# Cross attention on eight cores: transposes before or after the split into high and low fp16

## The chip, the cores and the metric

The kernel runs on the 8 cores of one Trainium2 chip. Each core takes 16 of the 128 batch rows and computes the whole layer for them; the cores exchange nothing. The metric is the device time of the slowest core in microseconds (us). TensorE is PE in the profile, VectorE DVE, ScalarE ACT, GpSimd POOL, SyncE SP.

## The reference

Three blocks in a row, each `x = x + block(layernorm(x))`: cross attention, causal self attention, and a feed-forward block with experts. The change lies in the first. For each batch row, with x of 32x256 and ctx of 257x256:

```python
q = (layernorm(x) @ Wq + bq)      # 16 heads of 128
k = (ctx @ Wk + bk)               # 4 heads of 128, each used by 4 heads of q
v = (ctx @ Wv + bv)
q, k = rmsnorm(q) * qn_w, rmsnorm(k) * kn_w
p = softmax(q @ k.T / sqrt(128) + mask)
x = x + (p @ v) @ Wo
```

Inputs and outputs are fp32. The kernel keeps that precision by carrying each matmul operand as a pair of fp16 numbers, high = fp16(a) and low = fp16(a - high), and by three fp16 matmuls for each product.

## The kernel before, in words

Cross attention takes the batch rows j = 0 to 15 in steps. Four steps i = 0 to 3 make a tile t of 128 rows of x (4 batch rows of 32), so j = 4t + i. A step works on three batch rows at once: it projects K and V of row j, computes scores and softmax of row j - 1, and turns P and sums P times V for row j - 2. Some steps have more to do: i = 0 turns Q of its tile (and the normed x, X, of the next), i = 1 projects Q of the next tile, i = 2 squares it and applies Wo to the last tile (W), i = 3 norms it. "Turn" is a transpose on TensorE against an identity into PSUM. The steps with j < 10 also split one piece of streamed weights.

The order of the work is written out by hand: each engine has its own list for a step, and it works through that list in order. A semaphore wait in the list holds everything behind it on that engine. The lists that matter here:

- TensorE: P turn (L774, called for P0, P1, Pe), K1 projection, K turn, V0 projection, scores (L829), V1 projection, the sum P times V (L845), W in i = 2, Q projections in i = 1, the K0 projection of row j + 1 (L782), in i = 0 the Q and X turns. K and V are projected in two halves of 128 context positions (K0, K1, V0, V1). Projections take turns in two PSUM banks: K0 of the next row goes where V0 was, so it starts when VectorE has read V0 (L564).
- VectorE: bias on K0 and K1 (L620, `k_b`), the small copy of Pe, copy of the turned K to SBUF (L643), four times scores to `s_n` with the row minimum (L654), K norm (`k_n`, L661), `1/sum` and `p_scl` (L668, L670), low part of V0 (L564), streamed piece (L131), low part of V1, low part of P (L696, four of 128x257), in i = 0 the copies of the turned Q and X, and last the low part of the sum (L750).
- ScalarE: high part of the context row j + 2 (`c_hl`, L458) at the start of the step, copies of the turned P (L483), eight squares of K with their sums (L442), high part of V0 (L448), streamed piece (L125), four exponentials (L506), high part of V1, high parts of P (L522) and K (L527), high part of the sum (L542).
- GpSimd: low part of the context row j + 2 (L376, waits for its high part `c_hi`), in i = 2 the first half of the Q weighting (L325), `k_ms` (L388) and `k_r = k_ms**-0.5` (L390), in i = 2 the second half of the Q weighting, in i = 3 the Q norm in two halves (L331), in i = 0 the low parts of Q (L338), low part of K (L409), in i = 0 of X, and the last column of P (L418).

`k_n` on VectorE waits for `k_r`. The context rows are loaded by SyncE into two buffers, and their fp16 pairs lie in three.

Of the kernel before, what the change touches and what calls it, by code (L numbers as in the profile page):

```python
# [8 lines left out]
F32 = mybir.dt.float32  # L9
# [124 lines left out]
def cross_attention(nc, io, sb_x, w, stream, tiles):  # L134
# [5 lines left out]
    with ExitStack() as ctx:  # L140
        sb = lambda name, shape, dt=F32: ctx.enter_context(nc.sbuf_tensor(name, shape, dt))
        sem = lambda name: ctx.enter_context(nc.semaphore(name))
        bank_t = [ctx.enter_context(nc.psum_tensor(f"turn{n}", [P, 1024], F16)) for n in range(3)]
# [12 lines left out]
        k_hl = sb("k_hl", [P, 2, KT, XKV * XD], F16)  # L156
# [5 lines left out]
        p_f = sb("p_f", [P, XKV, SE])  # L162
# [3 lines left out]
        late = sb("late", [P, 2 * XKV * SE + 2 * XKV * KT * P + 2 * XH * P], F16)  # L166
        cut = lambda at, n: late[:, at:at + n]
        p_hl = cut(0, 2 * XKV * SE).rearrange("p (l k e) -> p l k e", l=2, k=XKV)
        pT = cut(2 * XKV * SE, 2 * XKV * KT * P).rearrange("p (k l c n) -> p k l c n", k=XKV, l=2, c=KT)
        oT = cut(2 * XKV * (SE + KT * P), 2 * XH * P).rearrange("p (l h n) -> p l h n", l=2, h=XH)  # L170
# [6 lines left out]
        n_hl = sb("n_hl", [P, 2, HID], F16)  # L177
# [5 lines left out]
        q_hl = sb("q_hl", [P, 2, XH * XD], F16)  # L183
        q_sq = q_hl[:].rearrange("p l n -> p (l n)").bitcast(F32)
# [132 lines left out]
        def _(pool):  # L317
            by_head = lambda ap, half: ap[:, half * XH // 2 * XD:(half + 1) * XH // 2 * XD].rearrange("p (h d) -> p h d", h=XH // 2)

            def weigh_q(t, half):  # L320

                pool.wait_ge(m_read, projs.emptied(t, 1, f"Q{2 * half + 1}"))
                pool.wait_ge(weighed, 1)
                wait(pool, q_nd, 2 * (t + 1))
                pool.tensor_tensor(by_head(q_w, half), by_head(q_b, half), w["wqk"][:].unsqueeze(1).broadcast_to([P, XH // 2, XD]),  # L325
                                   ALU.mult).then_inc(q_wd, 1)
# [7 lines left out]
            def low_q(t, half):  # L334

                at = slice(half * XH // 2 * XD, (half + 1) * XH // 2 * XD)
                pool.wait_ge(q_hi, 2 * t + half + 1)
                pool.tensor_tensor(q_hl[:, 1, at], q_w[:, at], q_hl[:, 0, at], ALU.subtract).then_inc(q_lo, 1)  # L338

            pool.memset(w["ident"][:], 0.0).then_inc(setup, 1)  # L340
            pool.wait_ge(setup, 1)
            pool.affine_select(out=w["ident"][:], in_=w["ident"][:], compare_op=ALU.not_equal, fill=1.0, base=0,
                               pattern=[[-1, P]], channel_multiplier=1).then_inc(setup, 1)
            pool.memset(w["minus_half"][:], -0.5).then_inc(setup, 1)
            pool.wait_ge(setup, 3)

            def tile(t):
                for i in range(BT):
# [43 lines left out]
                    if i == 0 and has_tile(t):  # L392
                        low_q(t, 0)

# [9 lines left out]
                    if i == 0 and has_tile(t):  # L404
                        low_q(t, 1)
# [5 lines left out]
                    if i == 0 and has_norm(t + 1):  # L411
                        pool.wait_ge(n_hi, t + 2)
                        pool.tensor_tensor(n_hl[:, 1], n_x[:], n_hl[:, 0], ALU.subtract).then_inc(n_lo, 1)

                    if has(j - 1):
                        wait(pool, p_lo, j)
                        for r, part in enumerate((0, 1, 0)):
                            ins = pool.tensor_copy(p_end[:, 0:XKV * XR].rearrange("p (k r) -> p k r", k=XKV)[:, :, r], p_hl[:, part, :, LAST])  # L418
                        ins.then_inc(p_ends, 1)
# [3 lines left out]
        def _(act):  # L423
            def high_q(t, half):

                at = slice(half * XH // 2 * XD, (half + 1) * XH // 2 * XD)
                act.wait_ge(q_nd, 2 * t + half + 1)
                act.activation(q_hl[:, 0, at], q_w[:, at], ACT.Copy).then_inc(q_hi, 1)

            def square_q(t, half):  # L430
# [3 lines left out]
                if has_tile(t):  # L434
                    act.wait_ge(t_fill, turns.filled(t, 0, "Q3"))
# [13 lines left out]

            def tile(t):  # L450
                for i in range(BT):
                    j = row(t, i)

                    if has(j + 2):
                        act.wait_ge(ctx_loaded[i % 2], 16 * (2 * t + i // 2 + 2))
                        if has(j + 2 - C_RING):
                            act.wait_ge(m_fill, projs.filled(*step_before(t, i), "V1"))
# [18 lines left out]
                    if i == 0 and has_tile(t):  # L476
                        high_q(t, 0)
# [1421 lines left out]
```

## Time and profile before

| | us |
|---|---|
| median of 3 runs | 628.44 (626.3 to 629.96) |
| span of the profiled execution, slowest core (core 1) | 634.2 |
| spans of the other cores in that execution | 616.7 to 633.8 |
| busy: TensorE, VectorE | 458.0, 440.6 |
| busy: ScalarE, GpSimd | 328.7, 291.9 |

The profile names no other time of the profiled execution than its span, from the first to the last instruction. All rows are of core 1. Cross attention fills the span up to 384 us; its last P turn starts at 367.24 us. In a timeline row the numbers are start and duration in us, and the brackets at its end are the idle time before it and who ended that.

### The profile page before, as it was taken

The numbers are of one execution on the slowest core, as the hardware profiler recorded it, in microseconds if no ns is written. First come the engines' busy times: TensorE is split into PE (matmuls) and PEld (weight loads), VectorE is DVE, ScalarE is ACT, GpSimd is POOL, SyncE is SP. The second block draws the span as 40 slices with busy tenths as digits, with TensorE's granted clock in tenths as the row PEclk, the third lists the DMA queues.
The fourth block names the chain that finished last, engine by engine and source line by source line (L and its number), as shares of the span: only waits on it lengthen the run. The fifth ranks groups of instructions, "written<-read, shape, count | busy, mean of one in ns | idle before, by whom it ended". The sixth has DMA issues, their size and how long they took to land. (4 is left out here: it accounts for less than half of the span.)

```text
span 634.2 us, 9417 instructions; the slowest of 8 cores (616.7 to 634.2 us)
## 1 busy us (share of the span) xinstructions
PE 458.0 (72%) x3400; PEld 269.4 (42%) x3400; DVE 440.6 (69%) x777; ACT 328.7 (52%) x794; POOL 291.9 (46%) x263
## 2 busy tenths in 40 slices
PE   2247696568986788877989776465877665599995
PEld 1113353344563454634656453243544444344432
DVE  3387868797687986786866543889999994364222
ACT  3334567747575674566665521456565554224440
POOL 4378437463454724475422104676565553104421
PEclk9587999789896888878889659689898866568886
DMA  8631111011101002000000004312221110000000
GB/s 207 210 65 53 51 52 49 3 52 52 51 19 34 19 1 101 2 19 2 2 7 2 1 1 112 93 43 71 71 71 49 42 37 20 9 1 1 1 1 33
DMA packets 24223, 27.07 MB, mean 43 GB/s; under 512 B 2672, under 2 KB 19792, under 8 KB 23904
## 3 DMA queue, kind: packets, MB, share of 16 engines
q1 hardware_dynamic: 24176, 26.46, 15.1%
q8 instruction: 27, 0.44, 0.3%
q14 instruction: 20, 0.16, 0.1%
HBM read 24.65 MB, written 1.80 MB: 42 GB/s over the span
## 5 line engine op out<-in xcount | busy, mean ns | idle before, releaser
L782 PE MATMUL proj<-wkv_hl,c_hl 128*128 128x512 f16 x384 | 106.1, 419 | 25.5 <-DVE v_hl L564 21.2
L782 PEld LDWEIGHTS proj<-wkv_hl,c_hl 128*128 128x128 f16 x384 | 37.0, 104 | 68.6 <-issue 38.8
L483 ACT ACTIVATE late<-turn 128x1024 f16<-128x1024 f16 x32 | 31.0, 1021 | 64.1 <-PE turn L774 64.1
L409 POOL TENSOR_TENSOR k_hl<-k_n,k_hl 128x1024 f16<-128x1024 f32 x16 | 37.2, 2324 | 58.6 <-ACT k_hl L527 58.6
L696 DVE SCALAR_TENSOR_TENSOR late<-p_f,p_scl,late 128x257 f16<-128x257 f32 x64 | 55.6, 931 | 5.3 <-ACT late L522 5.3
L782 PE MATMUL proj<-wq_hl,nT 128*128 128x512 f16 x96 | 30.9, 487 | 24.7 <-DVE a_rot_q L744 20.8
L1307 PE MATMUL a_proj<-a_wqkv,nT 128*128 128x512 f16 x144 | 37.5, 406 | 11.1 <-DVE nT L1260 5.4
L442 ACT ACTIVATE k_sq<-k_b 128x128 f16<-128x128 f32 x128 | 37.6, 301 | 11.7 <-DVE k_b L620 11.7
L661 DVE TENSOR_TENSOR k_n<-k_b,k_r 128x1024 f32<-128x1024 f32 x16 | 38.4, 2398 | 5.3 <-POOL k_r L390 5.0
L1527 POOL TENSOR_TENSOR m_h<-m_hf,m_h 128x512 f16<-128x512 f32 (+1 forms) x18 | 21.0, 1181 | 43.2 <-ACT m_h L1556 43.2
L620 DVE SCALAR_TENSOR_TENSOR k_b<-proj,biases 128x512 f32<-128x512 f32 x32 | 21.7, 685 | 26.2 <-PE proj L782 26.0
L522 ACT ACTIVATE late<-p_f,p_scl 128x257 f16<-128x257 f32 x64 | 27.3, 500 | 24.1 <-issue 16.5
L774 PE MATMUL turn<-ident,late 128*128 128x128 f16 x256 | 22.7, 259 | 21.3 <-DVE late L696 20.6
L654 DVE CUSTOM_DVE_ANT_0 s_n<-score,mask_all 128x257 f32<-128x257 f32 x64 | 25.0, 424 | 16.3 <-PE score L829 16.0
L1655 DVE TENSOR_TENSOR m_hf<-m_up,m_sg 128x512 f32<-128x512 f32 (+1 forms) x18 | 12.2, 688 | 34.7 <-PE m_up L1729 19.2
L845 PE MATMUL sum<-late,v_hl 128*128 128x128 f16 x384 | 34.3, 229 | 1.0 <-ACT late L483 1.0
L506 ACT ACTIVATE p_f<-s_n,s_min 128x257 f32<-128x257 f32 x64 | 31.7, 497 | 5.8 <-DVE s_min L654 5.7
L829 PE MATMUL score<-kT,qT 128*128 128x257 f16 x192 | 28.4, 285 | 7.3 <-DVE s_min L654 4.6
L1054 POOL TENSOR_TENSOR a_s<-a_s,a_pscl 128x512 f32<-128x512 f32 x8 | 9.1, 1140 | 51.3 <-DVE a_pscl L1251 51.3
L774 PEld LDWEIGHTS turn<-ident,late 128*128 128x128 f16 x256 | 19.8, 118 | 27.0 <-DVE late L696 24.3
L1328 PE MATMUL a_proj<-a_wo,a_oT 128*128 128x256 f16 x192 | 30.7, 334 | 0.7 <-DVE a_oT L1214 0.7
L388 POOL TENSOR_SCALAR k_ms<-k_ss 128x8 f32<-128x8 f32 x16 | 3.1, 197 | 56.8 <-ACT k_sq L442 56.2
(235 smaller groups left out, 1209.0 us busy)
## 6 DMA issues: line engine op xcount, KB each, us to landing
c_in<-in_ctx SPq DMA_DIRECT2D x16, 256.0 KB, 3.3
w_stage<-in_a_Wqkv SPq DMA_DIRECT2D x6, 512.0 KB, 5.0
w_stage<-in_Wq SPq DMA_DIRECT2D x4, 512.0 KB, 8.0
w_stage<-in_Wo SPq DMA_DIRECT2D x4, 512.0 KB, 4.9
w_stage<-in_a_Wo SPq DMA_DIRECT2D x4, 512.0 KB, 6.7
a_v<-v_rows SPq DMA_DIRECT2D x32, 64.0 KB, 2.1
biases<-in_bq SPq DMA_DIRECT2D x1, 1024.0 KB, 11.2
biases<-in_a_b SPq DMA_DIRECT2D x1, 1024.0 KB, 6.3
```

The source lines that it names most:

```text
L409: pool.tensor_tensor(k_hl[:, 1], k_n[:], k_hl[:, 0], ALU.subtract).then_inc(k_lo, 1)
L442: act.activation(k_sq[:, c, k * XD:(k + 1) * XD], k_b[:, c, k * XD:(k + 1) * XD], ACT.Square, accum_out=k_ss[:, c * XKV + k:c * XKV + k + ...
L483: act.activation(pT[:, 2 * half:2 * half + 2].rearrange("p k l c n -> p (k l c n)"), bank_t[turns.bank(t, i, f"P{half}")][:], ACT.Copy).th ...
L506: ins = act.activation(p_f[:, k, :], s_n[:, k, :], ACT.Exp, bias=s_min[:, k:k + 1], scale=-1.0, accum_out=p_sum[:, k:k + 1])
L661: dve.tensor_tensor(k_n[:].rearrange("p c (k d) -> p (c k) d", k=XKV), k_b[:].rearrange("p c (k d) -> p (c k) d", k=XKV), k_r[:].unsqueeze ...
L696: ins = dve.scalar_tensor_tensor(out=p_hl[:, 1, k, :], in0=p_f[:, k, :], scalar=p_scl[:, k:k + 1], in1=p_hl[:, 0, k, :], op0=ALU.mult, op1 ...
L774: ins = pe.transpose(out[0:part.shape[-1], n * m:(n + 1) * m], part, ident[0:m, 0:m])
L782: ins = pe.matmul(out[0:a.shape[-1], 0:b.shape[-1]], a, b, start=(n == 0), stop=(n == len(terms) - 1))
L829: ins = pe.matmul(bank_s[k % 2][:], qT[:, x, k, b].rearrange("p g s -> p (g s)"), kT[(i - 1) % 2][:, y, k, :], start=(n == 0), stop=(n == 2))
L845: pe.matmul(bank_o[:, k, :], v_hl[b][:, x, c, k * XD:(k + 1) * XD], pT[:, k, y, c, :], start=(c == 0 and n == 0), stop=False)
L1307: ins = pe.matmul(out[:, 0:b.shape[-1]], a, b, start=(n == 0), stop=(n == len(terms) - 1))
L1328: ins = pe.matmul(bank_m[projs.bank(t, 0, "W")][:, 0:HID], oT[u % 2][:, a, n, g].rearrange("p b s -> p (b s)"), w["Wo"][:, b, (half(u) * U ...
```

## The change

P, K, Q and the normed x are turned as fp32, and each is split into high and low when it is read out of PSUM: ScalarE writes the high part (`high_turned`), VectorE subtracts it (`low_turned`). The high and low parts that were made ahead of the transposes are gone from ScalarE, GpSimd and VectorE. P is scaled by one VectorE `tensor_tensor` of 128x1028 in fp32; `p_f` has two buffers. The PSUM banks of the turns hold 512 fp32 columns (two heads of P, one half of K, four heads of Q), so each takes 4 transposes of fp32 in place of 8 of fp16. The low parts of P stand ahead of the second K bias on VectorE, and the high part of the context row j + 2 stands after the high part of V1 on ScalarE; on GpSimd the low part of that row stands where it stood. The streamed piece follows the exponentials on ScalarE.

```diff
-        bank_t = [ctx.enter_context(nc.psum_tensor(f"turn{n}", [P, 1024], F16)) for n in range(3)]
+        bank_t = [ctx.enter_context(nc.psum_tensor(f"turn{n}", [P, 512], F32)) for n in range(3)]
@@ gpsimd
-            def low_q(t, half):
...
-                    if has(j):
-                        pool.wait_ge(k_hi, j + 1)
-                        pool.tensor_tensor(k_hl[:, 1], k_n[:], k_hl[:, 0], ALU.subtract).then_inc(k_lo, 1)
...
                     if has(j - 1):
-                        wait(pool, p_lo, j)
-                        for r, part in enumerate((0, 1, 0)):
...
+                        pool.wait_ge(p_nd, j)
+                        if has(j - 2):
+                            pool.wait_ge(t_fill, turns.filled(t, i, "Pe"))
+                        pool.tensor_copy(ends[:, :, 2], p_f[:, :, LAST])
+                        pool.tensor_copy(ends[:, :, 0], p_f[:, :, LAST]).then_inc(p_end_hi, 1)
+                        pool.wait_ge(p_end_hi, j)
+                        pool.tensor_tensor(ends[:, :, 1], p_f[:, :, LAST], ends[:, :, 0], ALU.subtract).then_inc(p_ends, 1)
@@ scalar
+            def high_turned(t, i, name, out, src):
+
+                act.wait_ge(t_fill, turns.filled(t, i, name))
+                return act.activation(out, src(bank_t[turns.bank(t, i, name)][:]), ACT.Copy)
+
             def tile(t):
...
-                    if has(j + 2):
-                        act.wait_ge(ctx_loaded[i % 2], 16 * (2 * t + i // 2 + 2))
...
-                        act.activation(c_hl[(j + 2) % C_RING][:, 0], c_in[i % 2][:], ACT.Copy).then_inc(c_hi, 1)
...
                     if has(j):
                         wait(act, k_msd, j)
                         square_k(t, i, 0)
 
+                    if has(j - 1):
+                        wait(act, s_fill, XKV * (j - 2))
+                        for c in range(KT):
+                            high_turned(t, i, f"K{c}", kT[(i - 1) % 2][:, 0, :, c * P:(c + 1) * P],
+                                        lambda bank: bank.rearrange("p (k n) -> p k n", k=XKV)).then_inc(kT_hi, 1)
+
                     if has(j):
                         square_k(t, i, 1)
...
+                    if has(j) and j < STREAM_ROWS:
+                        stream.high(act, 6 + j)
+
                     if has(j):
                         high_v(t, i, 1)
 
+                    if has(j + 2):
+                        act.wait_ge(ctx_loaded[i % 2], 16 * (2 * t + i // 2 + 2))
+                        if has(j + 2 - C_RING):
+                            act.wait_ge(m_fill, projs.filled(*step_before(t, i), "V1"))
+                        act.activation(c_hl[(j + 2) % C_RING][:, 0], c_in[i % 2][:], ACT.Copy).then_inc(c_hi, 1)
+
...
-                    if has(j - 1):
-                        wait(act, t_fill, turns.filled(t, i, "Pe") if has(j - 2) else 0)
...
-                            ins = act.activation(p_hl[:, 0, k, :], p_f[:, k, :], ACT.Copy, scale=p_scl[:, k:k + 1])
-                        ins.then_inc(p_hi, 1)
-
-                    if has(j):
-                        act.wait_ge(k_nd, j + 1)
-                        act.activation(k_hl[:, 0], k_n[:], ACT.Copy).then_inc(k_hi, 1)
@@ vector
+            def low_turned(t, i, name, high_sem, count, out, high, src):
+
+                dve.wait_ge(high_sem, count)
+                dve.tensor_tensor(out, src(bank_t[turns.bank(t, i, name)][:]), high, ALU.subtract).then_inc(t_read, 1)
...
                         dve.tensor_scalar(p_scl[:], p_inv[:], PS, None, ALU.mult).then_inc(p_scd, 1)
+                        p_f = p_fs[(j - 1) % 2]
+                        dve.wait_ge(p_scd, j)
+                        dve.tensor_tensor(p_f[:], p_f[:], p_scl[:].unsqueeze(2).broadcast_to([P, XKV, SE]), ALU.mult).then_inc(p_nd, 1)
...
-                    if has(j - 1):
-                        dve.wait_ge(p_hi, j)
-                        for k in range(XKV):
-                            ins = dve.scalar_tensor_tensor(out=p_hl[:, 1, k, :], in0=p_f[:, k, :], scalar=p_scl[:, k:k + 1],
-                                                           in1=p_hl[:, 0, k, :], op0=ALU.mult, op1=ALU.subtract)
-                        ins.then_inc(p_lo, 1)
@@ tensor
-                        pe.wait_ge(p_lo, j - 1)
+                        pe.wait_ge(p_nd, j - 1)
                         for half in range(2):
-                            turn(t, i, f"P{half}", [p_hl[:, l, k, c * P:(c + 1) * P] for k in (2 * half, 2 * half + 1) for l in range(2) for c in range(KT)])
+                            turn(t, i, f"P{half}", [p_fs[j % 2][:, k, c * P:(c + 1) * P] for k in (2 * half, 2 * half + 1) for c in range(KT)])
...
-                        pe.wait_ge(k_lo, j)
+                        pe.wait_ge(k_nd, j)
                         for c in range(KT):
-                            turn(t, i, f"K{c}", [k_hl[:, l, c, k * XD:(k + 1) * XD] for l in range(2) for k in range(XKV)])
+                            turn(t, i, f"K{c}", [k_n[:, c, k * XD:(k + 1) * XD] for k in range(XKV)])
```

Q and X are turned and read in the same way. Around these lines, unchanged, GpSimd's list of a step keeps this order:

```python
if has(j + 2):
    pool.wait_ge(c_hi, j + 3)
    pool.tensor_tensor(c_hl[(j + 2) % C_RING][:, 1], ...)        # L376
...
if has(j):
    pool.tensor_scalar(k_ms[:], ...)                             # L388
    pool.tensor_tensor(k_r[:], k_ms[:], ..., ALU.pow)            # L390
```

The identity is made in fp32 at the start and copied to fp16, and the feed-forward block uses the same fp32 identity.

## Rows read from the trace of the kernel before

**Rows 1.** The page: the span, and two groups of its section 5

```profile
span 634.2 us, 9417 instructions; the slowest of 8 cores (616.7 to 634.2 us)
...
L409 POOL TENSOR_TENSOR k_hl<-k_n,k_hl 128x1024 f16<-128x1024 f32 x16 | 37.2, 2324 | 58.6 <-ACT k_hl L527 58.6
L696 DVE SCALAR_TENSOR_TENSOR late<-p_f,p_scl,late 128x257 f16<-128x257 f32 x64 | 55.6, 931 | 5.3 <-ACT late L522 5.3
```

**Rows 2.** Busy time, granted clock of single steps, start to start of the P turns

```profile
82.68:99.12 16.44, 11.44 (x98) 6.78 (x96) 13.49 (x24) 13.73 (x38) 6.44 (x4) 1.00 0.01 2
...
163.96:182.66 18.70, 16.67 (x146) 11.50 (x145) 15.55 (x27) 13.84 (x38) 6.88 (x7) 1.00 0.02 4
182.66:200.48 17.82, 11.79 (x98) 6.77 (x96) 16.24 (x27) 12.78 (x37) 12.97 (x8) 0.88 0.18 46
200.48:224.56 24.08, 18.70 (x133) 11.65 (x134) 19.33 (x35) 13.33 (x38) 13.95 (x17) 0.78 0.04 13
224.56:246.38 21.82, 19.24 (x122) 10.31 (x123) 15.87 (x32) 12.02 (x36) 8.09 (x9) 0.86 0.00 1
...
306.94:321.11 14.17, 11.52 (x97) 6.77 (x97) 11.80 (x27) 10.67 (x34) 4.12 (x4) 1.00 0.03 8
```

**Rows 3.** Timeline of VectorE, 160 to 206 us: start, us, engine, line

```profile
171.06 3.28 DVE L661 TENSOR_TENSOR k_n<-k_b,k_r 128x1024 f32<-128x1024 f32 x1
...
189.96 2.90 DVE L661 TENSOR_TENSOR k_n<-k_b,k_r 128x1024 f32<-128x1024 f32 x1
...
192.99 1.66 DVE L670 TENSOR_SCALAR p_scl<-p_inv 128x4 f32<-128x4 f32 x1
...
196.89 3.54 DVE L696 SCALAR_TENSOR_TENSOR late<-p_f,p_scl,late 128x257 f16<-128x257 f32 x4
```

**Rows 4.** Timeline of GpSimd, 160 to 206 us

```profile
186.77 1.16 POOL L376 TENSOR_TENSOR c_hl<-c_in,c_hl 128x512 f16<-128x512 f32 x1
188.01 0.20 POOL L388 TENSOR_SCALAR k_ms<-k_ss 128x8 f32<-128x8 f32 x1
188.29 1.64 POOL L390 TENSOR_TENSOR k_r<-k_ms,minus_half 128x8 f32<-128x8 f32 x1
189.89 4.73 POOL L331 TENSOR_TENSOR a_rot_q<-a_rot_q,q_r 128x1024 f32<-128x1024 f32 x2
```

**Rows 5.** Timeline of ScalarE, 160 to 206 us

```profile
169.35 1.05 ACT L125 ACTIVATE a_wqkv<-w_stage 128x1024 f16<-128x1024 f32 x1
...
181.35 0.62 ACT L458 ACTIVATE c_hl<-c_in 128x512 f16<-128x512 f32 x1
```

**Rows 6.** Timeline of ScalarE, 320 to 400 us

```profile
348.27 0.60 ACT L448 ACTIVATE v_hl<-proj 128x512 f16<-128x512 f32 x1
```

**Rows 7.** Timeline of VectorE, 320 to 400 us

```profile
347.32 1.22 DVE L661 TENSOR_TENSOR k_n<-k_b,k_r 128x1024 f32<-128x1024 f32 x1
...
348.74 1.28 DVE L564 SCALAR_TENSOR_TENSOR v_hl<-proj,v_hl 128x512 f16<-128x512 f32 x2
```

**Rows 8.** Timeline of TensorE, 320 to 400 us

```profile
340.23 1.06 PE L774 MATMUL turn<-ident,late 128*128 128x128 f16 x16
...
344.94 0.84 PE L829 MATMUL score<-kT,qT 128*128 128x257 f16 x6
...
354.26 1.89 PE L774 MATMUL turn<-ident,late 128*128 128x128 f16 x16 [3.74 <-DVE late L696]
```

**Rows 9.** Timeline of TensorE, 160 to 206 us

```profile
175.36 5.40 PE L782 MATMUL proj<-wo_hl,late 128*128 128x256 f16 x48 [1.11 <-DVE v_hl L564]
181.37 1.45 PE L782 MATMUL proj<-wkv_hl,c_hl 128*128 128x512 f16 x6 [0.61 <-DVE x_all L704]
182.66 1.06 PE L774 MATMUL turn<-ident,late 128*128 128x128 f16 x16
```

**Rows 10.** Timeline of TensorE, 0 to 66 us

```profile
47.42 5.30 PE L782 MATMUL proj<-wkv_hl,c_hl 128*128 128x512 f16 x12 [0.23 <-DVE k_b L620]
```

**Rows 11.** Timeline of TensorE, 569 to 572 us: transposes of fp32

```profile
569.92 1.23 PE L1750 MATMUL m_down<-m_ident,m_wide_share 128*128 128x128 f32 x8
```

More of the change, by code:

```diff
@@ L161, in cross_attention @@
         s_min = sb("s_min", [P, XKV])
-        p_f = sb("p_f", [P, XKV, SE])
+        p_fs = [sb(f"p_f{n}", [P, XKV, SE]) for n in range(2)]
+        p_f = p_fs[0]
         p_sum = sb("p_sum", [P, XKV])
@@ L495, in tile @@
                         high_v(t, i, 0)
-                        if j < STREAM_ROWS:
-                            stream.high(act, 6 + j)
-                    if i == 0 and has_tile(t):
-                        high_q(t, 1)
                     if has(j - 1):
-                        wait(act, p_lo, j - 1)
+                        if has(j - 3):
+                            act.wait_ge(t_fill, turns.filled(*step_before(t, i), "Pe"))
                         for k in range(XKV):
                             act.wait_ge(s_read, XKV * (j - 1) + k + 1)
-                            ins = act.activation(p_f[:, k, :], s_n[:, k, :], ACT.Exp, bias=s_min[:, k:k + 1], scale=-1.0,
+                            ins = act.activation(p_fs[(j - 1) % 2][:, k, :], s_n[:, k, :], ACT.Exp, bias=s_min[:, k:k + 1], scale=-1.0,
@@ L543, in tile @@
                                        scale=1 / PS).then_inc(o_hi, 1)
+                    if i == 0 and has_tile(t):
+                        wait(act, s_fill, XKV * BT * t)
+                        for k in range(XKV):
+                            high_turned(t, i, f"Q{k}", qT[:, 0, k], lambda bank: bank.rearrange("p (g b s) -> p b g s", g=XG, b=BT)).then_inc(qT_hi, 1)
+                    if i == 0 and has_norm(t + 1):
+                        if has_tile(t):
+                            act.wait_ge(m_fill, projs.filled(t - 1, 1, "Q3"))
+                        high_turned(t, i, "X", nT[:, 0].rearrange("p d n -> p (d n)"), lambda bank: bank[:, 0:DK * P]).then_inc(nT_hi, 1)
                     if t == -1 and i == 0:
@@ L595, in read_last_keys @@
                 dve.tensor_copy(kT_last.rearrange("p l k b -> p (l k b)"),
-                                bank_t[turns.bank(0, 0, "E")][:, 0:2 * XKV * rows]).then_inc(t_read, 1)
+                                bank_t[turns.bank(0, 0, "E")][:].bitcast(F16)[:, 0:2 * XKV * rows]).then_inc(t_read, 1)
             def tile(t):
@@ L617, in tile @@
                         wait(dve, k_sqd, KT * XKV * j)
[L618 to L621 removed]
+                        bias_k(t, i, 0)
                     if has(j - 2):
                         wait(dve, o_fill, j - 2)
[L625 removed]
+                        for half in range(2):
+                            at = slice(2 * half, 2 * half + 2)
+                            low_turned(t, i, f"P{half}", pT_hi, 2 * (j - 2) + half + 1, pT[:, 1, at].rearrange("p k c n -> p (k c n)"),
+                                       pT[:, 0, at].rearrange("p k c n -> p (k c n)"), lambda bank: bank)
+                        dve.wait_ge(t_fill, turns.filled(t, i, "Pe"))
+                        dve.tensor_copy(pT_end[:], bank_t[turns.bank(t, i, "Pe")][0:ENDS, :].bitcast(F16)[:, 0:P]).then_inc(t_read, 1)
+                    if has(j):
+                        bias_k(t, i, 1)
                     if i == 0 and has_norm(t + 1):
@@ L665, in tile @@
                         dve.wait_ge(exp_done, j)
[L666 to L667 removed]
+                        wait(dve, p_nd, j - 1)
                         dve.reciprocal(p_inv[:], p_sum[:]).then_inc(link_p, 1)
@@ L755, in tile @@
                         dve.wait_ge(rot_in, 2 * 16)
-                        dve.wait_ge(q_lo, 2 * tiles)
+                        dve.wait_ge(t_fill, turns.filled(tiles - 1, 0, "Q3"))
                         for n in range(2):
@@ L763, in _, with turn @@
         def _(pe):
-            ident = w["ident"]
-            def turn(t, i, name, parts):
-                who, n = turns.held_before(t, i, name)
-                if who:
-                    wait(pe, T_READ[who], n)
-                out = bank_t[turns.bank(t, i, name)]
+            def turn(t, i, name, parts, ident=w["ident32"]):
+                wait(pe, t_read, turns.held_before(t, i, name)[1])
+                out = bank_t[turns.bank(t, i, name)][:]
+                if ident is not w["ident32"]:
+                    out = out.bitcast(F16)
                 for n, part in enumerate(parts):
```

126 lines of the change are left out of this document (43 added, 83 removed).

## The prediction

> **What bounds the kernel now.** I read the page first [rows 1]: the span of core 1 is 634.2 us. Then I cut cross attention into its steps, from the start of one P turn on TensorE to the next [rows 2]. A plain step takes 14.2 to 19 us, one with Q turns (i = 0) 24.1, one with Q projections (i = 1) 21.8, one with W (i = 2) 18.7. The twelve steps j = 2 to 13 run from 82.68 to 321.11 us: 238.4 us. In most of them VectorE is the busiest engine, 16.24 of 17.82 us in j = 7, beside 11.79 of TensorE.
>
> The timeline of j = 7 says what VectorE does with them. The norm of K starts at 189.96, right behind `k_r`, which GpSimd ends at 189.93 [rows 3, 4]. It takes 2.90 us there and 1.22 in a step where GpSimd is idle [rows 3, 7]; `p_scl`, four elements, takes 1.66 us. Both end when one of the two `a_rot_q` operations on GpSimd ends (189.89 to 194.62) [rows 4]. So VectorE stands still while GpSimd works on large operands. The low part of P follows from 196.89 for 3.54 us [rows 3], over GpSimd's low part of K (2.3 us each time [rows 1]). The P turn of the next step waits for its end. That low part, 55.6 us over 16 steps [rows 1], is what the change takes off the path.
>
> **What it gives.** Of a step I write times from its P turn as T+. In j = 15, without streamed weights, Wo or a collision, the norm of K starts at T+7.1 (347.32 less 340.23) and the next P turn at 354.26, 6.9 us after the norm began [rows 7, 8]. In the new kernel what stands between them is: the norm, reciprocal and `p_scl`, 1.4 us to the next start [rows 7], 0.2 for one more wait of the kind that lies between such small operations; the scaling of P, as large as the norm and of the same operation, 1.15 from start to start; low part of V0, 0.6; the gap to TensorE, 0.15; the K0 projection, 182.66 less 181.37 = 1.3 [rows 9]. That is 4.8 us, 2.1 less. Where the norm of K or `p_scl` collided only with the low part of Q on GpSimd (i = 0, now gone) it gives more.
>
> Reading the turns costs about what it did. VectorE's low parts out of PSUM are 128x512 with one fp16 operand in SBUF, like the low part of V (0.68 us, 0.64 from start to start in a pair) [rows 7]: 1.2 us for K in place of two copies, 1.2 more for P, between the K biases, where VectorE waited for TensorE anyway. ScalarE's part stands ahead of each, so I put the scores at T+5.2 in place of T+4.7 [rows 8]: +0.5 us a step.
>
> The transposes of fp32 have a row: eight of 128x128 run in 1.23 us in the feed-forward block, against 1.06 for sixteen of fp16 [rows 8, 11]. I take +0.1 us per turn of eight. The Trainium skill, "FP8 and Floating Point Precision", section "TensorE Precision Notes", says that true fp32 takes four passes through the array. By that rule eight would take twice the sixteen, 2.1 us, and the sum would grow by 0.9 us a turn; the row holds the same instruction, and contradicts it for transposes.
>
> **What it moves, and what that costs.** The high part of context row j + 2 is moved on ScalarE from the start of the step to behind the high part of V1. GpSimd's list is not changed: the low part of that row, which waits for the high part, still stands ahead of `k_ms` and `k_r`. So `k_r` of this step, and with it the norm of K on VectorE, and all that is queued behind the norm (`p_scl`, the scaling, the low parts of V0 and V1, hence K0 and the next P turn) now waits until ScalarE is through with the exponentials and V1. Before, GpSimd had the high part long ahead. Counted from rows: the high part of V1 starts at T+8.0 (348.27) [rows 6, 8], now T+8.5; 0.5 to its successor; 0.6 for the high part of the context [rows 5]; 0.1; then from the start of GpSimd's low part to the norm 189.96 less 186.77 = 3.2 [rows 3, 4]. The norm starts at **T+12.9** instead of T+7.1. In streamed steps (j < 10) ScalarE's piece stands in front too, 0.9 of its 1.05 [rows 5]: T+13.8. Steps 14 and 15 load no context and are spared.
>
> Step lengths follow, with TensorE at the speed of these rows. Plain: 12.9 + 3.5 + 1.3 = 17.7 (j = 13, before 14.2). i = 3: the two GpSimd operations still collide with norm and `p_scl`, 4.7 us from 189.96 to 194.65 [rows 3], so 13.8 + 4.7 + 2.0 + 1.3 = 21.8 (before 17.8), 20.9 unstreamed. i = 2: the first weighting of Q, some 2.35 us [rows 4], is queued behind the same wait and ahead of `k_r`, and the second collides with the norm (3.28 us [rows 3]): 16.15 + 5.75 = 21.9 to the start of W, and W to the next P turn is 182.66 less 175.36 = 7.3 [rows 9]: 29.2 (before 18.7); 23.2 in j = 2, without W; 28.3 in j = 10. i = 0: 17.55 to K0, 1.3, then 18 fp32 transposes through three banks, 2.4 plus 1.0 for banks and 0.5 that VectorE lags: 22.8 (before 24.1: here the collision with the low part of Q is gone), 21.9 in j = 12. i = 1: 17.3, 24 projections at K0's pace 5.2, a bank 0.5, K0 1.3: 24.3 (before 21.8). Sum of j = 2 to 13: 23.2 + 2 x 21.8 + 2 x 22.8 + 2 x 24.3 + 29.2 + 28.3 + 20.9 + 21.9 + 17.7 = 279.0, and 2 us for the lag that the query sums leave in VectorE after i = 2. That is 281 - 238.4 = **+42.6**. Steps 0 and 1 have the same new wait: +5. Steps 14 to 16 keep the gain of 2.1 and less: -4.5. Together +43.
>
> **The clock.** After the sum, at about T+11, TensorE has nothing until T+16.4 or later. Before, it was idle for 3.74 us and then turned P at half pace, 1.89 us [rows 8], and after the start-up wait twelve projections took 5.30 us where six take 1.46 at 2.4 GHz [rows 9, 10]; granted clocks of 0.78 and 0.88 stand in the steps with such gaps [rows 2]. With 5 to 10 us of idleness in each of 13 steps I expect the 1.2 GHz level at K0, the P turn and part of K1: nothing if the clock holds, at most 1.3 + 1.1 + 0.7 = 3.1 a step, 40 in all. In i = 1 and after W part is hidden. I take 22, a bit over half.
>
> The rest has one answer each: the identity copy and the fp32 fill at the start 0.5 us beside the first load; GpSimd's last column of P waits for `p_nd` and is done long before Pe; self attention and feed-forward unchanged. No DMA is added; SyncE's loads wait for low parts of earlier rows, a step ahead, and lose only slack. Sum: 43 + 22 = +65, 634.2 + 65 = 699. The runs' median is 628.44, 0.9% under the profiled span, so **693 us**.
>
> **Rivals.** (A) The forecast, 0.85. (B) Faster: the place of the context's high part does not decide, because ScalarE reaches it before `k_r` is due. The norm then stays at T+7.7, and steps take about 15.5 (i = 3), 20.6 (i = 2), 17.2 (i = 0), 19.3 (i = 1), 73 a tile in place of 82.4: -9 for 3.3 tiles, 604, or 598 at the median. It decides if c_hi comes before the last square of K, T+5.5. Against it: ScalarE's order puts V1 and the exponentials in front, and those start after T+5.9. For it: GpSimd and VectorE lose over 90 us of work [rows 1]. 0.08. (C) The wait is there, but the clock holds and the gains are larger than counted, so that they nearly cancel: within 0.5%, 0.02. (D) The fp32 transposes cost four passes or the half clock throughout: 330 of them at 0.11 us more, +30, 720: 0.05. That the change doesn't do what it says is excluded by the code.
>
> **Numbers.** 0.5% is about what a measurement of this kernel can tell from no change. Slower is A and D, 0.90; same 0.02; faster 0.08. The range ends at 655, a little under the case without any loss of clock (677, or 671 at the median) with the gains of a step one us larger, and at 715, with the clock lost everywhere; A's own range is the same.
>
> **What would show it.** In the new profile GpSimd's L376 successor waits for ScalarE's `c_hl` in 14 steps; the K norm waits for `k_r`, five us after the last score; GpSimd's first query weighting in i = 2 lies directly ahead of `k_ms`; TensorE is idle before K0 and W for 5 to 10 us, and steps at i = 2 approach 30 us. L696 is gone, and VectorE is busy for less. If `k_n` starts within 1 us of the last `s_n`, the forecast is wrong and B holds.

## The result: 694.6 us, slower, and the profile after

The changed kernel takes 694.6 us in the median of 4 runs against 628.8 before: ratio 1.106, 95% interval 1.101 to 1.110. One of the four, 710.6 us, fell in a slower state of the chip, in which the cores of one die show a lower granted clock, and the ratio leaves it out. The profiled execution spans 692.6 us on its slowest core, core 2, against 634.2 [rows 1], +58.4.

Three lines of the page of the changed kernel (column behind the second bar: idle time of the engine just before the group, and who ended it):

```profile
span 692.6 us, 8642 instructions; the slowest of 8 cores (685.2 to 692.6 us)
...
L644 DVE TENSOR_TENSOR k_n<-k_b,k_r 128x1024 f32<-128x1024 f32 x16 | 31.0, 1938 | 90.9 <-POOL k_r L382 90.9
...
L368 POOL TENSOR_TENSOR c_hl<-c_in,c_hl 128x512 f16<-128x512 f32 x16 | 18.8, 1177 | 161.3 <-ACT c_hl L493 161.3
```

The low part of P and the low part of K [rows 1] are gone. The kernel has 775 instructions less, 660 of them TensorE's, since one fp32 transpose stands for two of fp16. VectorE now waits 90.9 us for `k_r` ahead of the norm of K, and GpSimd, which computes `k_r`, waits for ScalarE's high part of the context row. The step j = 10 (i = 2) shows the chain. Timelines of ScalarE, GpSimd, VectorE and TensorE, 300 to 345 us, of the changed kernel; the step's P turn starts at 295.74:

```profile
304.35 0.57 ACT L423 ACTIVATE v_hl<-proj 128x512 f16<-128x512 f32 x1
304.83 0.62 ACT L493 ACTIVATE c_hl<-c_in 128x512 f16<-128x512 f32 x1
```
```profile
305.53 1.16 POOL L368 TENSOR_TENSOR c_hl<-c_in,c_hl 128x512 f16<-128x512 f32 x1 [17.23 <-ACT c_hl L493]
306.64 2.34 POOL L322 TENSOR_TENSOR a_rot_q<-a_rot_q,wqk 128x1024 f32<-128x1024 f32 x1
309.07 0.20 POOL L380 TENSOR_SCALAR k_ms<-k_ss 128x8 f32<-128x8 f32 x1
309.35 1.64 POOL L382 TENSOR_TENSOR k_r<-k_ms,minus_half 128x8 f32<-128x8 f32 x1
```
```profile
302.95 0.42 DVE L638 CUSTOM_DVE_ANT_0 s_n<-score,mask_all 128x257 f32<-128x257 f32 x1
...
311.02 3.35 DVE L644 TENSOR_TENSOR k_n<-k_b,k_r 128x1024 f32<-128x1024 f32 x1 [7.64 <-POOL k_r L382]
...
314.69 1.23 DVE L655 TENSOR_TENSOR p_f<-p_f,p_scl 128x1028 f32<-128x1028 f32 x1
315.84 1.28 DVE L537 SCALAR_TENSOR_TENSOR v_hl<-proj,v_hl 128x512 f16<-128x512 f32 x2
```
```profile
316.67 8.04 PE L756 MATMUL proj<-wo_hl,late 128*128 128x256 f16 x48 [10.18 <-DVE v_hl L537]
...
326.61 1.04 PE L748 MATMUL turn<-ident,p_f 128*128 128x128 f32 x8
```

The last score is read at 303.3. ScalarE ends its exponentials and the high part of V1 first, and only then makes the context's high part. GpSimd had been idle for 17.23 us. It still does the low part and a weighting of Q, and then `k_r`; VectorE starts the norm at T+15.3. Behind it come the scaling of P and the low part of V0, on which W waits; TensorE was idle for 10.18 us and needs 8.04 for W, where j = 6 of the kernel before needed 5.40 [rows 9].

Steps of the changed kernel, from P turn to P turn (length, then busy time of TensorE, weight loads, VectorE, ScalarE, GpSimd, then the granted clock):

```profile
190.05:221.21 31.16, 18.98 (x131) 12.50 (x130) 14.79 (x26) 11.48 (x35) 8.13 (x8) 0.78 0.08 26
221.21:244.63 23.42, 12.83 (x82) 7.04 (x81) 15.76 (x26) 9.72 (x33) 11.28 (x10) 0.83 0.12 35
244.63:269.57 24.94, 17.12 (x101) 10.70 (x99) 13.78 (x30) 12.10 (x38) 5.40 (x9) 0.82 0.03 11
269.57:295.74 26.17, 19.08 (x106) 9.55 (x107) 15.12 (x30) 10.12 (x34) 4.66 (x7) 0.87 0.00 1
...
372.43:392.05 19.62, 13.08 (x82) 7.06 (x83) 11.49 (x25) 9.16 (x33) 3.67 (x7) 0.87 0.04 6
```

These are j = 6, 7, 8, 9 and 13; before they took 18.70, 17.82, 24.08, 21.82 and 14.17 [rows 2]. VectorE and ScalarE are busy for less in each of them, and all but j = 8 are clearly longer; j = 8, which lost the most work, is longer by 0.9 us.

### The profile page after: what moved, and what is told of

It is laid out like the page before. It is cut to its first block and busy times, and to the rows that moved or that the text cites. A ratio compares the mean times of both kernels' runs of the same rounds, so it can differ in the third digit from the quotient of the medians.

```text
span 692.6 us, 8642 instructions; the slowest of 8 cores (685.2 to 692.6 us)
## 1 busy us (share of the span) xinstructions
PE 449.8 (65%) x3070; PEld 263.8 (38%) x3070; DVE 416.3 (60%) x745; ACT 291.8 (42%) x754; POOL 238.0 (34%) x235
## 3 DMA queue, kind: packets, MB, share of 16 engines
q1 hardware_dynamic: 24176, 26.46, 13.4%
## 5 line engine op out<-in xcount | busy, mean ns | idle before, releaser
L756 PE MATMUL proj<-wkv_hl,c_hl 128*128 128x512 f16 x384 | 107.7, 423 | 73.9 <-DVE v_hl L537 69.8
L644 DVE TENSOR_TENSOR k_n<-k_b,k_r 128x1024 f32<-128x1024 f32 x16 | 31.0, 1938 | 90.9 <-POOL k_r L382 90.9
L368 POOL TENSOR_TENSOR c_hl<-c_in,c_hl 128x512 f16<-128x512 f32 x16 | 18.8, 1177 | 161.3 <-ACT c_hl L493 161.3
L428 ACT ACTIVATE late<-turn 128x512 f16<-128x512 f32 x32 | 18.1, 596 | 113.2 <-PE turn L748 112.9
L756 PE MATMUL proj<-wo_hl,late 128*128 128x256 f16 x192 | 28.8, 324 | 22.8 <-DVE v_hl L537 21.4
L479 ACT ACTIVATE p_f<-s_n,s_min 128x257 f32<-128x257 f32 x64 | 31.8, 498 | 10.9 <-DVE s_min L638 10.9
L638 DVE CUSTOM_DVE_ANT_0 s_n<-score,mask_all 128x257 f32<-128x257 f32 x64 | 24.7, 424 | 15.2 <-PE score L803 15.2
L756 PEld LDWEIGHTS proj<-wo_hl,late 128*128 128x128 f16 x192 | 21.9, 116 | 29.1 <-issue 21.7
L505 ACT ACTIVATE late<-sum 128x512 f16<-128x512 f32 x16 | 9.5, 596 | 55.4 <-PE proj L756 42.0
L756 PEld LDWEIGHTS proj<-wq_hl,nT 128*128 128x128 f16 x96 | 11.5, 124 | 52.3 <-issue 39.1
L1009 POOL TENSOR_TENSOR a_qks<-a_qk,a_rot_q 128x512 f32<-128x512 f32 x16 | 27.3, 1725 | 4.2 <-DVE a_qk L1130 4.2
L1628 DVE TENSOR_TENSOR m_hf<-m_up,m_sg 128x512 f32<-128x512 f32 (+1 forms) x18 | 12.1, 688 | 26.2 <-PE m_up L1708 10.9
L818 PEld LDWEIGHTS sum<-late,v_hl 128*128 128x128 f16 x384 | 23.7, 100 | 8.5 <-DVE pT_end L606 1.8
```

The costliest lines, as they stand in the source:

```text
L368: pool.tensor_tensor(c_hl[(j + 2) % C_RING][:, 1], c_in[i % 2][:], c_hl[(j + 2) % C_RING][:, 0], ALU.subtract).then_inc(c_lo, 1)
L479: ins = act.activation(p_fs[(j - 1) % 2][:, k, :], s_n[:, k, :], ACT.Exp, bias=s_min[:, k:k + 1], scale=-1.0, accum_out=p_sum[:, k:k + 1])
L638: dve.tensor_tensor_reduce(out=s_n[:, k, :], in0=bank_s[k % 2][:], in1=w["mask"][:], scale=-(XD ** -0.5), scalar=3e38, op0=ALU.add, op1=AL ...
L644: dve.tensor_tensor(k_n[:].rearrange("p c (k d) -> p (c k) d", k=XKV), k_b[:].rearrange("p c (k d) -> p (c k) d", k=XKV), k_r[:].unsqueeze ...
L756: ins = pe.matmul(out[0:a.shape[-1], 0:b.shape[-1]], a, b, start=(n == 0), stop=(n == len(terms) - 1))
L818: pe.matmul(bank_o[:, k, :], v_hl[b][:, x, c, k * XD:(k + 1) * XD], pT[:, y, k, c, :], start=(c == 0 and n == 0), stop=False)
```

## The experiments

All ratios are to the kernel before, run on the same chip.

**e1_high_early: one half of the move undone.**

```diff
 @@ changed kernel, scalar
             def tile(t):
                 for i in range(BT):
                     j = row(t, i)
+                    if has(j + 2):
...
+                        act.activation(c_hl[(j + 2) % C_RING][:, 0], c_in[i % 2][:], ACT.Copy).then_inc(c_hi, 1)
...
                         high_v(t, i, 1)
-                    if has(j + 2):
...
-                        act.activation(c_hl[(j + 2) % C_RING][:, 0], c_in[i % 2][:], ACT.Copy).then_inc(c_hi, 1)
```

> The changed kernel with the high part of context row j + 2 put back at the start of ScalarE's step, where it stood in the kernel before; nothing else. Theory A (the wait of k_r behind that high part is the whole loss, the turning of fp32 and the splitting out of PSUM are a gain): the norm of K starts within 1 us of the last s_n, at about T+7.7, the gap before K0 shrinks from 5 to 10 us to under 3, and the kernel is faster than before: 598 us, between 588 and 612, against 629 and 695. Rival R1 (fp32 transposes, PSUM reads by ScalarE and the longer VectorE list between the K biases cost more than the removed low parts gave, and the wait only sits on top): it stays above 640. Rival R2 (TensorE's clock is lost anyhow, since transposes replace matmul work): granted clock in cross attention stays at about 0.8 and the time lies between 615 and 640.

593.8 us, ratio 0.946 (0.944 to 0.948). Moving one block of five lines takes 100.8 us off. In its trace the norm of K starts at T+7.6 in j = 10, as soon as the last score is read, where the changed kernel has T+15.3. R1 and R2 are out: the fp32 way itself gains, and the granted clock of the cores is 0.86 to 0.90. Steps of this kernel, j = 9, 10, 11 and 12 (i = 1, 2, 3, 0):

```profile
205.34:223.86 18.52, 17.20 (x105) 9.01 (x106) 15.12 (x30) 10.56 (x35) 8.11 (x9) 1.00 0.01 1
223.86:245.91 22.05, 18.39 (x131) 12.34 (x130) 13.43 (x25) 10.65 (x34) 4.70 (x6) 0.92 0.21 74
245.91:263.08 17.17, 12.82 (x83) 7.04 (x82) 14.38 (x25) 8.88 (x32) 11.22 (x10) 0.87 0.05 17
263.08:280.40 17.32, 14.94 (x100) 9.45 (x99) 12.45 (x28) 10.52 (x36) 4.34 (x9) 0.93 0.01 2
```

These four steps take 75.1 us. The same four take 102.9 in the changed kernel and 82.4 in the kernel before.

**e2_low_late: the other end of the wait.**

```diff
 @@ changed kernel, gpsimd
-                    if has(j + 2):
-                        pool.wait_ge(c_hi, j + 3)
-                        pool.tensor_tensor(c_hl[(j + 2) % C_RING][:, 1], c_in[i % 2][:], c_hl[(j + 2) % C_RING][:, 0], ALU.subtract).then_inc(c_lo, 1)
...
                         norm_q(t, 1)
+                    if has(j + 2):
+                        pool.wait_ge(c_hi, j + 3)
+                        pool.tensor_tensor(c_hl[(j + 2) % C_RING][:, 1], ...).then_inc(c_lo, 1)
                     if has(j - 1):
                         p_f, ends = p_fs[(j - 1) % 2], ...
```

> The changed kernel with the other end of the same wait moved: ScalarE's list is as changed (high part late), but GpSimd's low part of context row j + 2 stands behind k_ms, k_r and the work on Q. Theory A: it does not matter which end is mended; the norm of K is prompt again and the time is that of the first experiment plus at most 1.2 us a step where the low part now meets the norm, p_scl or the scaling of P on VectorE: 600 to 618. A rival that puts the loss on the late high part itself (TensorE's K0 or the context load coming late for want of c_lo) expects no gain here, 680 or more, as c_lo comes later still.

597.2 us, ratio 0.952 (0.950 to 0.953). The high part of the context is as late as in the changed kernel, its low part later still, and nearly all of the loss is gone. So neither is late for its own reader, K0. It was the order on GpSimd, low part before `k_r`, together with the late high part, that cost the time. Expected were 600 to 618; the result lies 3 us below that, so the meeting of the low part with VectorE's operands cost less than I had allowed.

**e3_before_high_late: the wait alone.** The kernel before, with the `if has(j + 2)` block of ScalarE moved behind `high_v(t, i, 1)` and nothing else changed.

> The kernel before, with only the high part of context row j + 2 moved behind the high part of V1 on ScalarE. Theory A: the wait alone. The norm of K goes from T+7.1 to about T+12.5 in 14 steps (75 us), the first weighting of Q is queued behind it in i = 2 (+7), and TensorE loses clock (+10 to 20): 629 + 90 = 719, between 700 and 735, slower than the changed kernel itself. Rival R1 (the wait costs little, the fp32 way costs the rest): under 670.

710.4 us, ratio 1.132 (1.130 to 1.134). The costliest groups of this kernel show the same sign as the changed one:

```profile
L661 DVE TENSOR_TENSOR k_n<-k_b,k_r 128x1024 f32<-128x1024 f32 x16 | 38.6, 2415 | 87.1 <-POOL k_r L390 87.1
```

The wait costs 710.4 - 627.7 = 82.7 in the kernel before, and 694.6 - 593.8 = 100.8 in the changed one; the fp32 way gives 627.7 - 593.8 = 33.9 without the wait, and 710.4 - 694.6 = 15.8 with it. The two don't add up; what they share was not taken apart.

**e4_weigh_ahead** and **e10_stream_behind: two links of the chain.** In e4 `weigh_q(t, 0)` stands ahead of GpSimd's wait for `c_hi`; in e10 `stream.high(act, 6 + j)` stands behind the context's high part on ScalarE. Both start from the changed kernel.

> The changed kernel with GpSimd's first weighting of Q (i = 2) put ahead of its wait for the context's high part. Theory A: the weighting of 2.34 us no longer lies between that wait and k_r in the steps with i = 2 (four of them), so these steps lose 2.3 us each: 695 - 8 = 687 (684 to 691). If something else than k_r ends the wait in these steps, no change (695).

> The changed kernel with ScalarE's streamed piece moved behind the high part of the context row. Theory A counts 0.9 us of it in the chain to k_r in each of the ten steps with j < 10: 694.6 - 9 = 685.5, between 683 and 689. If the chain does not pass through ScalarE behind the exponentials, no change.

688.0 us (ratio 1.097, 1.095 to 1.098) and 687.4 us (1.097, 1.095 to 1.099): 6.6 and 7.2 us less than the changed kernel. That kernel was not measured together with them, and its ratio is known to half a per cent only, 3 us either way; by the ratios the gains are 5.8 and 5.5. The traces say it more sharply. In e4 the norm of K starts at T+13.64 in j = 6, in the changed kernel at T+15.95, which is the 2.3 us of the weighting. It does so in three steps, j = 2, 6 and 10, and not in the four that I had counted: the first weighting stands in a step that has no row of K yet. Three times 2.3 is 6.9. In e10 the norm starts at T+15.19 in j = 6 and at T+13.45 in j = 7, in the changed kernel at T+15.95 and T+14.21: 0.76 earlier, where I had counted 0.9. The chain passes through both.

**e5_filler: the clock.** The changed kernel, with matmuls that nobody reads in TensorE's gap:

```diff
 @@ changed kernel, tensor, behind the sum P times V
+                    if has(j - 2) and has(j + 2):
+                        nxt = (t, 0, "Q0") if i == 0 else (t + (i + 1) // BT, (i + 1) % BT, "P0")
+                        wait(pe, t_read, turns.held_before(*nxt)[1])
+                        for n in range((20, 20, 44, 40)[i]):
+                            pe.matmul(bank_t[turns.bank(*nxt)][:], w["ident"][:], w["Wkv"][:, 0, 0, 0, :], start=True, stop=True)
```

> The changed kernel with work added for TensorE: behind the sum of each step j = 2 to 13, 20 matmuls (i = 0 and 1), 44 (i = 2) or 40 (i = 3) of 128x512 into the PSUM bank that the next turn fills, never read. They fill the gap in which TensorE waits, some 4.3 to 9.5 us of it, and end before its next work is due. Theory A with a clock term of 22 us: K0, W and the P turns after the gap run at full pace, W in 5.4 us instead of 8.04, and the kernel is 15 to 25 us faster although it does more work: 675, between 665 and 682. Rival (the cold stretches are hidden or the clock falls all the same): 690 to 700, no gain.

673.6 us, ratio 1.076 (1.072 to 1.079): 21.0 us less (19 by the ratios) by doing more. Its TensorE timeline at the step shown above:

```profile
295.02 9.67 PE L827 MATMUL turn<-wkv_hl,ident 128*128 128x512 f16 x44
305.29 5.40 PE L756 MATMUL proj<-wo_hl,late 128*128 128x256 f16 x48 [0.60 <-DVE v_hl L537]
...
312.59 1.04 PE L748 MATMUL turn<-ident,p_f 128*128 128x128 f32 x8
```
```profile
284.34:312.59 28.25, 26.32 (x175) 15.68 (x173) 13.65 (x25) 10.54 (x34) 8.14 (x8) 1.00 0.16 58
```

W takes 5.40 us instead of 8.04, and the step 28.25 instead of 30.87 us. The granted clock of this step is 1.00, the 2.4 GHz level throughout.

**e8_pool_reads: where the fp32 way's gain comes from.** e1 with one operation put back on GpSimd, of the size of its old low part of K:

```diff
 @@ e1, gpsimd, ahead of the last column of P
+                    if has(j):
+                        pool.wait_ge(k_nd, j + 1)
+                        pool.tensor_tensor(spare[:], k_n[:].rearrange("p c n -> p (c n)"), k_n[:].rearrange("p c n -> p (c n)"), ALU.subtract).then_inc(spared, 1)
```

> The first experiment's kernel with one GpSimd operation of 128x1024 put back where its low part of K stood (it subtracts k_n from itself into a spare buffer that nobody reads, and starts when the norm of K is done). Theory: of the gain over the kernel before, a large part is that this operation no longer blocks VectorE; p_scl or the scaling of P then waits for up to 2.3 us in each step, on the path: +2 us a step, 594 + 28 = 622, between 612 and 632. Rival (the gain comes from the four low parts of P that are gone, the collision only took their slack): 594 to 600.

628.1 us, ratio 1.002 (1.000 to 1.004): the whole gain of e1 is gone. VectorE and GpSimd in one step (230 to 262 us), then that step from P turn to P turn:

```profile
235.59 1.88 DVE L658 TENSOR_SCALAR p_scl<-p_inv 128x4 f32<-128x4 f32 x1
237.50 1.23 DVE L661 TENSOR_TENSOR p_f<-p_f,p_scl 128x1028 f32<-128x1028 f32 x1
```
```profile
235.55 1.89 POOL L396 TENSOR_TENSOR spare<-k_n 128x1024 f16<-128x1024 f32 x1 [1.49 <-DVE k_n L650]
```
```profile
226.08:248.85 22.77, 19.94 (x106) 9.82 (x106) 16.83 (x30) 10.57 (x36) 10.00 (x10) 0.85 0.00 1
```

`p_scl`, four elements, takes 1.88 us instead of 0.17 and ends with GpSimd's operation. The stall is 1.7 us, the step is 4.2 us longer than e1's j = 9 (22.77 against 18.52), and the granted clock falls from 1.00 to 0.85. In this step TensorE is idle for 2.04 us ahead of the 24 Q projections and needs 8.24 us for them; in e1 they take 5.5:

```profile
239.48 8.24 PE L762 MATMUL proj<-wq_hl,nT 128*128 128x512 f16 x24 [2.04 <-DVE v_hl L542]
```

Over the sixteen steps `p_scl` and the scaling of P are busy for 25.3 us more than in e1. Groups of VectorE from 60 to 340 us of e1, then from 60 to 370 us of e8 (x16 | busy us, mean ns):

```profile
L655 DVE TENSOR_TENSOR p_f<-p_f,p_scl 128x1028 f32<-128x1028 f32 x16 | 19.7, 1229 | 0.6
L652 DVE TENSOR_SCALAR p_scl<-p_inv 128x4 f32<-128x4 f32 x16 | 7.2, 449 | 0.5
```
```profile
L658 DVE TENSOR_SCALAR p_scl<-p_inv 128x4 f32<-128x4 f32 x16 | 27.6, 1727 | 0.5
L661 DVE TENSOR_TENSOR p_f<-p_f,p_scl 128x1028 f32<-128x1028 f32 x16 | 24.6, 1538 | 0.6
```

The rest of the 34 fits what TensorE's clock adds, as in this step, but was not taken apart. In the kernel before, GpSimd's low part of K met another operation, the low part of P (min, median, max in ns):

```profile
L696 DVE SCALAR_TENSOR_TENSOR late<-p_f,p_scl,late x64: 472/481/2355, 73.2 to 366.7; 128x257 f16<-128x257 f32 x64
```

At its median the 64 would be busy for 30.8 us; they were for 55.6 [rows 1]. The 24.8 us between them are about what the operation put back costs in e8. So the collision in the kernel before has the size of the one in e8, but it fell on another operation and at another place of the list. That a single GpSimd operation is worth the whole gain does not prove that nothing else contributed: in e8 and e1 alike the low parts of P are gone from the place ahead of the P turn, and no run has them back without the collision.

**e6_v0_ahead** and **e7_pool_moved: a version that beats both kernels.**

```diff
 @@ e6: e1, vector
+                    if has(j):
+                        low_v(t, i, j, 0)
                     if has(j):
                         dve.wait_ge(k_rs, j + 1)
...
-                    if has(j):
-                        low_v(t, i, j, 0)
 @@ e7: e6, gpsimd
+                    if i == 0 and has_tile(t):
+                        norm_q(t - 1, 0)
+                        norm_q(t - 1, 1)
...
                     if i == 2 and has_tile(t + 1):
                         weigh_q(t, 0)
+                    if i == 2 and has_tile(t + 1):
+                        weigh_q(t, 1)
...
-                    if i == 2 and has_tile(t + 1):
-                        weigh_q(t, 1)
...
-                    if i == 3 and has_tile(t + 1):
-                        norm_q(t, 0)
...
```

> The first experiment's kernel (high part early) with VectorE's low part of V0 moved ahead of the norm of K. Theory: what now ends the gap before K0, W and the Q projections is the low part of V0 behind norm, p_scl and the scaling of P; it moves up to T+8.6, so W starts at once after the sum (1.9 us earlier, and warm: 1.6 more), K0 in i = 3 runs under the scaling (2.6 us), about 7 us a tile: 572, between 566 and 582, against 593.8. If the P turn's wait for the scaling is the only bound, the gain is nothing or the norm's 0.6 us delay shows: 590 to 600.

> The same, and GpSimd's large operations on Q moved to where VectorE has only one operand in SBUF: the second weighting ahead of k_ms in i = 2, the two halves of the Q norm from behind k_r in i = 3 to the start of the next step. Theory (VectorE stands still while GpSimd reads large operands): norm of K takes 1.22 us in every step and p_scl 0.17, some 3 us less in i = 3 of which 2 on the path, little in i = 2 where W binds: 565, between 558 and 575. Rival (the moved norm delays GpSimd's k_r and the last column of K in i = 0 by as much): equal to the previous one.

570.9 us (ratio 0.910, 0.906 to 0.914) and 563.1 us (0.899, 0.895 to 0.902). In e7 the norm of K takes the same in all steps (min, median, max in ns), and the steps j = 10 to 13 run at the full granted clock:

```profile
L645 DVE TENSOR_TENSOR k_n<-k_b,k_r x16: 1212/1215/1224, 51.7 to 286.9; 128x1024 f32<-128x1024 f32 x16
```
```profile
201.92:219.92 18.00, 16.67 (x131) 11.46 (x130) 11.43 (x25) 10.65 (x34) 4.41 (x6) 1.00 0.26 91
219.92:232.46 12.54, 11.55 (x82) 6.73 (x81) 11.22 (x25) 8.88 (x32) 6.90 (x9) 1.00 0.08 22
232.46:248.14 15.68, 13.81 (x100) 8.70 (x99) 12.35 (x29) 10.41 (x36) 7.64 (x11) 1.00 0.01 2
248.14:260.73 12.59, 11.81 (x82) 6.74 (x83) 11.27 (x25) 9.22 (x34) 3.68 (x7) 1.00 0.01 2
```

TensorE is busy for 11.55 of 12.54 us in j = 11, so in this step it is the bound now.

**e9_before_v0_ahead: the same edit in the kernel before.**

> The kernel before with the same edit as in e6: VectorE's low part of V0 ahead of the norm of K. Theory: here the P turn waits for the low part of P at the end of a VectorE list that is nearly gapless, so an earlier K0 or W saves little: the order of the list changes, not its length. Gain only where W binds (i = 2, 2 us): 622, between 616 and 630. If the V0 position were the limit whatever the rest, it would give what it gave in e6, 23 us: 605.

620.9 us, ratio 0.991 (0.989 to 0.994): 6 us, against 23 in e6. That fits what I expected: here the P turn waits for the low part of P at the end of VectorE's list, which the edit does not shorten.

## Why the prediction held, and where its terms were off

The forecast was 693 us for 694.6, by rival A. **The wait** was the point, and e1, e2 and e3 show it from three sides: with either end mended the loss is gone, and alone it makes the kernel before slower. Its links were counted nearly right. In j = 10 the norm of K starts at T+15.3 (12.9 and 2.35 forecast), in the streamed steps j = 3 to 9 with no weighting at T+14.1 to T+15.2 (13.8 forecast). The steps with Q turns are the latest of these, 14.9 and 15.2, by over a microsecond more than forecast.

**The steps.** For j = 2 to 13 the forecast was 281 us with TensorE at speed, and 22 for the clock, 303; the trace has 90.81 to 392.05, 301.2. Every single step is longer than its forecast at speed, by 0.8 us (j = 2, 24.0 for 23.2) to 2.6 us (j = 10, 30.9 for 28.3), and the twelve together by 22.2, for the 24 that the lag and the clock were given. In j = 11 the norm starts 13.4 us after the P turn, not 12.9, so the lag that W and the query sums leave was 0.5 us there, as supposed:

```profile
340.05 2.90 DVE L644 TENSOR_TENSOR k_n<-k_b,k_r 128x1024 f32<-128x1024 f32 x1 [5.25 <-POOL k_r L382]
```

Two of the sums, 5.75 and 17.55, hold about 0.2 us that no term names. **The clock** term was a choice between 0 and 40; e5 gives 21.0 back, or 19 by the ratios, for the forecast's 22. That it came so near is luck: nothing in the rows of the kernel before set it at "a bit over half".

**The ends** were mis-sized. Steps 0 and 1 lost 8.1 us (first P turn at 90.81 less 82.68), not 5. The forecast gave a plain step 17.7 - 14.2 = 3.5, which makes 7 for two; the 5 was too low by its own terms. Steps 14 to 16 gave 6.1 instead of 4.5 (40.0 us against 46.1). Up to the last P turn the loss is 8.1 + 62.8 - 6.1 = 64.8 us, and the forecast was 65.1 (42.6 + 5 - 4.5 + 22): the errors of the three terms, 3.1, -1.8 and -1.6, cancel.

What follows the last P turn, which I left at zero, took 260.5 us against 267.0 (to the end of the span). The other cores of both traces settle where this comes from. Core 1 and core 2 of the kernel before, then core 2 of the changed kernel, from the last P turn to the end:

```profile
367.24:634.20 266.96, 191.32 (x1485) 113.66 (x1485) 169.14 (x288) 116.70 (x189) 114.59 (x89) 0.78 0.14 39
```
```profile
364.25:620.60 256.35, 180.41 (x1485) 110.90 (x1485) 169.56 (x288) 116.27 (x189) 114.79 (x89) 0.83 0.14 41
```
```profile
432.05:692.60 260.55, 181.80 (x1477) 111.45 (x1477) 170.53 (x290) 115.42 (x189) 114.94 (x89) 0.83 0.14 40
```

In that execution of the kernel before, cores 0, 1, 6 and 7 needed 266.9 to 267.3 us at a granted clock of 0.76 to 0.78, and the other four 255.8 to 259.7 us at 0.82 to 0.83. In the changed kernel all eight needed 256.4 to 260.6 us at 0.82 to 0.84. For the same 1485 instructions TensorE of core 1 is busy 10.9 us longer than that of core 2. So the 6.4 us go with the lower clock of four cores in that execution of the kernel before, and are not the change's. The span of 634.2 that I started from was untypically long by about that much, which is why the medians lie 65.8 us apart (694.6 less 628.8) and the spans only 58.4. Scaling the sum to the median took it out again. That the total came out within 2 us rests on this and on the terms that cancel.

One reading of mine was wrong. In j = 7 of the kernel before I had the norm of K end with one of the two `a_rot_q` operations of GpSimd. One by one they are:

```profile
189.89 1.89 POOL L331 TENSOR_TENSOR a_rot_q<-a_rot_q,q_r 128x1024 f32<-128x1024 f32 x1
```
```profile
191.75 2.87 POOL L331 TENSOR_TENSOR a_rot_q<-a_rot_q,q_r 128x1024 f32<-128x1024 f32 x1
```

The first ends at 191.78 and the norm at 192.86, 1.1 us later, about what it takes alone (1.22). The second lasts 1 us longer than the first. So the two engines held each other up in turn; only `p_scl` ends with a GpSimd operation. The 4.7 us that I took for the two is what the rows show all the same.

**Rival B** is what e1 is: I gave 598 for it and 73 us a tile; it measures 593.8 and 75.1. Had GpSimd's list been changed too, it would have been the outcome. **Rival C** is out by e5: the clock did not hold. **Rival D**, fp32 transposes at four passes, is out by the rows: eight take 1.04 us at the full clock and 1.91 at 1.2 GHz, as sixteen of fp16 did [rows 8]. (Its 330 transposes at 0.11 us are 36 us, not the 30 that I wrote.) The +0.1 us a turn that I took from the feed-forward block was too much; there the eight took 1.23 [rows 11]. The four passes that the Trainium skill gives for true fp32 ("FP8 and Floating Point Precision", section "TensorE Precision Notes") do not show in the transposes of these traces.

What I had of **the gain** was near in size and incomplete in cause. I named the low parts of P on VectorE as what leaves the path, 3.5 us a step. Some 25 of their 55.6 us lie above their median pace, which is how they meet GpSimd's low part of K, and e8 shows what such a meeting costs: one operation of that size on GpSimd, put back, takes as much as the whole gain. How much of the 33.9 us is owed to either was not separated.

On such collisions the page "SBUF — State Buffer" of the Trainium skill, section "SBUF: two separate sides", says that what the two engines share is an exclusive lock: where a VectorE operation runs in a two-port mode, or has two inputs in SBUF while the GpSimd operation reads SBUF, whoever starts first has the shared ports for the whole instruction, and the other blocks. The rows of e8 agree in time: `p_scl` starts 0.04 us behind GpSimd's operation and ends with it, 1.88 us beside GpSimd's 1.89 and 0.17 alone. In which of the two ways `p_scl` comes under the rule no run shows.

## What to carry to other kernels

Where an operation is moved to a later place in one engine's list, look in every other list for the wait on its semaphore, and read what is queued behind that wait: here a load for the step after next held up the norm of this one, and 14 waits of 6 to 8 us outweighed all that the change removed. A stall that leaves TensorE idle is paid again in its clock, so price it higher than its length (about 20 us of the 101 here). And when large operands of GpSimd and VectorE meet in SBUF, try moving one of them: in e7 that alone gave 7.8 us.

## What the runs showed of the hardware

Two things were new to me. A transpose of fp32 costs what two of fp16 cost, at either clock: eight in 1.04 us, shown above, and in 1.91 us behind a gap (timeline of TensorE, changed kernel), where sixteen of fp16 took 1.06 and 1.89 [rows 8]:

```profile
114.78 1.91 PE L748 MATMUL turn<-ident,p_f 128*128 128x128 f32 x8
```

The granted clock is 0.50 in the first row below, which is this turn, and 1.00 in the second, which is the turn at 326.61:

```profile
114.78:116.70 1.92, 1.92 (x10) 1.58 (x8) 1.89 (x4) 0.60 (x1) 0.29 (x1) 0.50 0.00 0
326.61:327.65 1.04, 1.04 (x10) 0.87 (x8) 1.01 (x3) 0.32 (x1) 0.00 (x0) 1.00 0.00 0
```

The other: the idle time just ahead of W does not tell by itself whether W loses speed. Its 48 matmuls took 8.04 us after 10.18 us of idleness in the changed kernel and 7.07 us after only 2.33 in e1. In e5, where TensorE had been kept busy up to 0.60 us before, they took 5.40. But in the kernel before they took 5.40 us after 1.11 us of idleness [rows 9], and 7.05 us after 1.12 in j = 10, where the granted clock was 1.00 up to the start of W and 0.76 during it. A timeline of TensorE in e1, then in the kernel before:

```profile
236.94 7.07 PE L756 MATMUL proj<-wo_hl,late 128*128 128x256 f16 x48 [2.33 <-DVE v_hl L537]
```
```profile
257.78 7.05 PE L782 MATMUL proj<-wo_hl,late 128*128 128x256 f16 x48 [1.12 <-DVE v_hl L564]
```
